# Where each expert's product is weighed and added: VectorE from PSUM, in place of ScalarE and GpSimd

## The chip, the cores and the metric

The kernel runs on the 8 cores of one Trainium2 chip. Each core computes its own share of the output without talking to the others; four cores share one sequence of 1024 tokens and each of them delivers 256 of its rows. The time is the device time of the slowest core in microseconds. A core has five engines, each with its own in-order queue of instructions: TensorE (PE, matmuls; its weight loads are shown as PEld), VectorE (DVE), ScalarE (ACT), GpSimd (POOL) and SyncE (SP, which here issues the DMAs). The engines meet only at semaphores: an instruction waits until a counter has reached a value, and whatever stands behind it in the same queue waits too.

## The reference, cut to what matters

A state-space block (scan) comes first and then four transformer layers with hidden width 128. The second half of each layer is a mixture of 8 experts; every expert is computed for every token and weighed by a router value that is zero for all but two of them:

```python
def _moe(x, wr, wg, wu, wd):
    logits = x @ wr
    probs = jax.nn.softmax(logits, axis=-1)
    topv, topi = jax.lax.top_k(probs, K)            # K = 2
    topv = topv / jnp.sum(topv, axis=-1, keepdims=True)
    comb = jnp.sum(jax.nn.one_hot(topi, E, dtype=x.dtype) * topv[..., None], axis=-2)
    out = jnp.zeros_like(x)
    for e in range(E):                              # E = 8, FF = 256
        h = jax.nn.silu(x @ wg[e]) * (x @ wu[e])
        out = out + comb[..., e:e + 1] * (h @ wd[e])
    return out
...
        res = x
        h = _rms(x, ln2_w[l])
        h = _moe(h, wr[l], wg[l], wu[l], wd[l])
        x = jnp.clip(res + h, -100.0, 100.0)
```

The line `out = out + comb * (h @ wd[e])` is the one that the change is about. The kernel adds each weighed product straight to the residual.

## The kernel before, in words

After the scan the whole program is laid out as a list of slots, built by `make_schedule` from written tables of positions. Each engine walks over the same slots `k` and in each of them does its part of the step that stands there, or that stood there some slots (a lag) ago. So the order on every queue is fixed by the position tables, the lags and the order of the calls within the engine's `for k in range(NS)` loop.

In layers 0 to 2 a layer has 128 slots of attention ("unit": scores, softmax, values of one head and 128 queries) and 32 slots of experts ("gu": gate and up product of one half `fh` of the 256 inner features). The experts' slots run over two chunks `c` of 512 tokens and 8 experts `e` each, two halves per expert. The last layer has 16 such slots with 256 tokens. That makes 56 experts' steps in all: 48 over 512 tokens (four tiles of 128) and 8 over 256 (two tiles).

An expert half passes through these steps, all counted by semaphores:

- TensorE `gate_up(m)`: six matmuls into two PSUM banks (each product is split into a high and a low part, L1752 to L1754). It waits for the low parts of the expert's weights (`s_glo`) and for `half(m-2)` (`s_a`), which frees the banks.
- ScalarE `gate(m)` (L1073): Silu of the one bank. ScalarE also makes the high part of the next weights (`expert_high`, L1113).
- VectorE `half(m)` (L1473): Silu times the other bank. VectorE makes the low part (`expert_low`, L1547).
- Two slots after the expert's second half, TensorE `down(m)` (L1927): 16 products of 128 columns into bank 4 or 5 (`ps_t`), one bank per expert in turn.
- In the same slot ScalarE `weigh_expert` (L1087): four copies of 128x128 from that bank to SBUF (`y_sb`), scaled by the token's router value `comb`. In the same slot GpSimd `add_expert` (L858): one sum of 128x512 into the residual `x`.

The router of a chunk stands at its own slot (`rt`). VectorE runs `router_first` one slot later, ScalarE an Exp (L1096) two slots later, and VectorE `router_rest` (L1511 to L1532, thirteen steps, each waiting for the one before) three slots later. The second chunk's router falls into the experts' slots of the first chunk, and `router_rest` there falls into the slot of the second chunk's first half. In the last layer it falls into the slot of the first half of all.

The next layer's first work is drawn forward into the experts' slots of the second chunk: one RMS norm (L1338 to L1372) and six "qk" items (projections with rotation: L1017 on ScalarE; L646, L650, L1415, L1423 or L1430 on VectorE; four DMAs for the swap of halves). The banks `ps_t`, in which `down` puts its products, are the banks of the attention's transposes (L1869), and the SBUF ring `prob`, of which `y_sb` was the fourth part, is that of its exponentials (L1059).

## Time and profile before

| what | us |
|---|---|
| median of the 3 runs shown | 1391.04 |
| the three runs | 1391.04, 1391.04, 1381.52 |
| the profiled execution | 1382.65 |
| its span on the slowest core, core 2 | 1380.9 |
| spans of the 8 cores | 1374.0 to 1380.9 |
| PE busy | 1270.4 (92%) |
| VectorE busy | 937.1 (68%) |
| ScalarE busy | 987.3 (71%) |
| GpSimd busy | 122.2 (9%) |

The profile is one execution, taken on the slowest core. Its span lacks 1.8 us of the device time. The clock that TensorE was granted is a mean of 0.973 of full speed on that core. In the profile a line of instructions carries the kernel's line number, the tile written and the tiles read; what stands in brackets behind it is the idle time of the engine just before, and what ended it. The experts' slots of layers 0, 1 and 2 lie at about 410 to 503, 772 to 865 and 1135 to 1226 us, those of the last layer at 1348 to 1374 us.

### The profile page before, as it was taken

How to read it: one execution, taken by the hardware profiler on the slowest of the kernel's cores; microseconds unless marked ns; L12 is line 12 of the kernel's file. 1: busy time of each engine (PE TensorE's matmuls, PEld its weight loads, DVE VectorE, ACT ScalarE, POOL GpSimd, SP SyncE). 2: the span in 40 equal slices, each digit the busy share in tenths (PEclk: the TensorE clock that was granted, in tenths of full speed). 3: DMA queues.
4: the chain of work that ended last, by engine and by line, in shares of the span. 5: the costliest groups of instructions: out<-in, count | busy, mean ns of one | idle time of the engine just before them, and what ended most of it. 6: DMA issues, size and time to landing. Idle time of an engine off the chain costs nothing.

```text
span 1380.9 us, 25801 instructions; the slowest of 8 cores (1374.0 to 1380.9 us)
## 1 busy us (share of the span) xinstructions
PE 1270.4 (92%) x8579; PEld 980.8 (71%) x8579; DVE 937.1 (68%) x1925; ACT 987.3 (71%) x2466; POOL 122.2 (9%) x137
## 2 busy tenths in 40 slices
PE   7895889999999989999999999899999999988987
PEld 3653667777778866677777787667777778866766
DVE  6676888876644688887675367788876644657844
ACT  3653888878775678898787566888878765657854
POOL 2341000000002220000000022100000002220001
PEclk9996999999999999999999999999999999989998
DMA  5001121101001231110010013221101001121100
GB/s 180 2 0 35 48 57 45 26 20 30 13 18 43 68 95 45 45 45 22 18 28 7 28 54 90 64 53 43 26 21 24 24 13 43 52 72 39 43 13 28
DMA packets 36226, 55.89 MB, mean 40 GB/s; under 512 B 7808, under 2 KB 17024, under 8 KB 35584
## 3 DMA queue, kind: packets, MB, share of 16 engines
q1 hardware_dynamic: 36096, 54.23, 14.8%
q8 instruction: 72, 1.18, 0.4%
q14 instruction: 58, 0.48, 0.1%
HBM read 32.05 MB, written 0.13 MB: 23 GB/s over the span
## 4 chain that ended last, share of the span: by engine, by line
PE 65%; issue 14%; DVE 11%; ACT 6%; DMA 1%; SPq 1%; POOL 1%; ACTq 0%; DVEq 0%; POOLq 0%
PE ps_o L1892 13%; PE ps_t L1869 12%; PE ps_s L1846 8%; PE ps_s L1848 6%; PE ps_t L1927 5%; PE ps_s L1752 3%; PE ps_s L1753 3%; PE ps_s L1754 3%; PE ps_o L1810 3%; ACT arena L1059 2%; DVE arena L1174 2%; PE ps_s L1853 1%; PE ps_t L1702 1%; PE ps_o L1879 1%; DVE qs L1430 1%
## 5 line engine op out<-in xcount | busy, mean ns | idle before, releaser
L1437 DVE TENSOR_REDUCE negmax<-ps_s 128x1 f32<-128x1024 f32 (+7 forms) x416 | 316.9, 770 | 124.9 <-PE ps_s L1853 122.1
L1036 ACT ACTIVATE arena<-ps_t 128x512 f32<-128x512 f32 (+3 forms) x624 | 294.4, 516 | 122.2 <-PE ps_t L1869 121.5
L1059 ACT ACTIVATE arena<-ps_s,negmax 128x1024 f32<-128x1024 f32 (+7 forms) x416 | 322.2, 775 | 33.9 <-DVE negmax L1437 31.4
L1869 PE MATMUL ps_t<-ident,arena 128*128 128x128 f32 x1920 | 280.7, 274 | 8.2 <-ACT arena L1036 4.0
L1846 PE MATMUL ps_s<-k_hi,qs 128*128 128x512 f32 (+2 forms) x624 | 251.8, 404 | 15.3 <-ACT arena L1059 9.5
L1892 PE MATMUL ps_o<-arena 128*64 128x256 f32 x1920 | 230.2, 384 | 6.3 <-issue 6.2
L1869 PEld LDWEIGHTS ps_t<-ident,arena 128*128 128x128 f32 x1920 | 209.0, 141 | 14.7 <-issue 8.7
L1848 PE MATMUL ps_s<-k_lo,qs 128*128 128x512 f32 (+2 forms) x624 | 214.8, 351 | 0.0
L1892 PEld LDWEIGHTS ps_o<-arena 128*64 128x64 f32 x1920 | 132.0, 136 | 76.1 <-issue 22.9
L1846 PEld LDWEIGHTS ps_s<-k_hi,qs 128*128 128x128 f32 x624 | 118.4, 190 | 72.2 <-issue 54.9
L1473 DVE TENSOR_TENSOR arena<-arena,ps_s 128x512 f32<-128x512 f32 (+1 forms) x112 | 72.4, 647 | 97.3 <-ACT arena L1073 93.1
L1848 PEld LDWEIGHTS ps_s<-k_lo,qs 128*128 128x128 f32 x624 | 118.9, 191 | 12.2
L858 POOL TENSOR_TENSOR x<-x,arena 128x512 f32<-128x512 f32 x48 | 63.7, 1327 | 653.0 <-ACT arena L1087 653.0
L1073 ACT ACTIVATE arena<-ps_s 128x512 f32<-128x512 f32 (+1 forms) x112 | 63.3, 570 | 64.2 <-PE ps_s L1754 64.0
L1752 PE MATMUL ps_s<-h_hi,wg_hi 128*128 128x512 f32 (+1 forms) x224 | 93.0, 415 | 15.7 <-DVE wg_lo L1547 8.9
L1927 PEld LDWEIGHTS ps_t<-arena 128*128 128x128 f32 x832 | 101.5, 193 | 4.2 <-DVE arena L1473 0.2
L1927 PE MATMUL ps_t<-arena 128*128 128x128 f32 x832 | 102.9, 276 | 0.0
L1460 DVE TENSOR_TENSOR arena<-ps_o,r_out 128x256 f32<-128x256 f32 x104 | 43.9, 422 | 75.3 <-PE ps_o L1892 58.4
L1087 ACT ACTIVATE arena<-ps_t,comb 128x128 f32<-128x128 f32 x208 | 59.9, 368 | 48.5 <-PE ps_t L1927 48.5
L1059 ACT ACTIVATION_READ_ACCUMULATOR arena<-ps_s,negmax 128x1 f32 x416 | 93.3, 224 | 0.0
L1853 PE MATMUL ps_s<-causal_b,ident_b 128*128 128x128 bf16 x384 | 88.6, 231 | 0.0
L1753 PE MATMUL ps_s<-h_lo,wg_hi 128*128 128x512 f32 (+1 forms) x224 | 87.2, 389 | 0.0
(218 smaller groups left out, 1829.6 us busy)
## 6 DMA issues: line engine op xcount, KB each, us to landing
arena<-arena SPq DMA_DIRECT2D x328, 64.0 KB, 2.0
arena<-w_gate_up SPq DMA_DIRECT2D x56, 256.0 KB, 2.7
wqkv<-w_attn SPq DMA_DIRECT2D x28, 192.0 KB, 2.5
arena<-w_down SPq DMA_DIRECT2D x4, 1024.0 KB, 6.9
wo<-w_o SPq DMA_DIRECT2D x28, 128.0 KB, 2.1
wlay<-w_layer SPq DMA_DIRECT2D x4, 133.0 KB, 5.6
hT<-u_feat SPq DMA_DIRECT2D x2, 256.0 KB, 4.5
x<-u_tok SPq DMA_DIRECT2D x1, 512.0 KB, 6.8
```

The source lines that it names most:

```text
L1036: act.activation(prob_t[:, quad, p, hh, k0:k1, :], ps_t[:, ch % 2, 0:(k1 - k0) * P].rearrange("p (k n) -> p k n", n=P), ACT.Copy).then_inc ...
L1059: act.activation(prob[:, n % R_PROB, 0:w], scores_of(n, 0, w), ACT.Exp, bias=negmax[:, n % R_ROW:n % R_ROW + 1], accum_out=rowsum[:, n % R ...
L1437: dve.tensor_reduce(negmax[:, n % R_ROW:n % R_ROW + 1], scores_of(n, 0, UNITS[n][6] * P), AX.X, ALU.max, negate=True).then_inc(s_m, 1)
L1473: dve.tensor_tensor(a_t[:, yi % 2, fh, 0:n], sg[:, m % 2, 0:n], bank(m % 2 * 2 + 1)[:, 0:n], ALU.mult)\
L1752: pe.matmul(dst, w_hi, hi, start=True, stop=False)
L1753: pe.matmul(dst, w_hi, lo, start=False, stop=False)
L1846: pe.matmul(dst, q, k_hi[:, g, k0 * P:k0 * P + w], start=True, stop=False)
L1848: ins = pe.matmul(dst, q, k_lo[:, g, k0 * P:k0 * P + w], start=False, stop=not last)
L1853: ins = pe.matmul(scores_of(n, *cols), ident_b[:, :], mask[:, :], start=False, stop=True)
L1869: ins = pe.transpose(ps_t[:, ch % 2, k % CT * P:(k % CT + 1) * P], prob[:, n % R_PROB, k * P:(k + 1) * P], ident[:, :])
L1892: ins = pe.matmul(head_rows(j)[hh * HD:(hh + 1) * HD], v_all[:, kt, g * HD:(g + 1) * HD], prob_t[:, j % 2, :, hh, kt, :], start=(kt == 0), ...
L1927: ins = pe.matmul(bank(4 + yi % 2)[:, t * P:(t + 1) * P], a_t[:, yi % 2, fh, t * P:(t + 1) * P], wd[:, e, fh * P:(fh + 1) * P], start=(fh ...
```

## The change

VectorE takes over both steps. For each of the four (or two) tiles it issues one operation that reads the product from the PSUM bank, multiplies it by the token's router value and adds the residual. ScalarE's `weigh_expert`, GpSimd's sum, the tile `y_sb` and the semaphore `s_yw` go. TensorE's waits on `s_yw` (for a free bank) become waits on `s_ya`, which now counts VectorE's sums. Within a slot, VectorE's calls are put into another order: `expert_low` ahead of `half`, `router_rest` behind both (it stood ahead of the items and of `half`), then the new `add_expert`.

```diff
@@ gpsimd
-            def add_expert(m):
...
-                pool.wait_ge(s_yw, yi + 1)
...
-                pool.tensor_tensor(dst[:, tiles, :], dst[:, tiles, :], y_sb[:, yi % 2, 0:tiles_of(l, 1, c), :], ALU.add)\
-                    .then_inc(s_ya, 1)
@@ scalar
-                if l > 0 and n == first_unit(l) + 3:
-                    act.wait_ge(s_ya, first_gu(l) // 2)
...
-            def weigh_expert(m):
...
-                for t in range(tiles_of(l, 1, c)):
-                    ins = act.activation(y_sb[:, yi % 2, t, :], bank(4 + yi % 2)[:, t * P:(t + 1) * P], ACT.Copy,
-                                         scale=comb[:, c * CT + t, e:e + 1])
-                ins.then_inc(s_yw, 1)
@@ vector
+            def add_expert(m):
+                _, l, c, e, _ = GUS[m]
+                yi, dst = m // 2, stream(l, 1)
+
+                dve.wait_ge(s_dn, yi + 1)
+                dve.wait_ge(s_rv, (ROUTER["rt", l, c] + 1) * N_RV)
+                if e:
+                    dve.wait_ge(s_ya, yi)
+                else:
+                    dve.wait_ge(s_clip, clips_before(l, 1, c) + 1)
+                for t in range(tiles_of(l, 1, c)):
+                    row = dst[:, c * CT + t, :]
+                    ins = dve.scalar_tensor_tensor(out=row, in0=bank(4 + yi % 2)[:, t * P:(t + 1) * P],
+                                                   scalar=comb[:, c * CT + t, e:e + 1], in1=row,
+                                                   op0=ALU.mult, op1=ALU.add)
+                ins.then_inc(s_ya, 1)
@@ vector, the loop over slots
-                ev = side_at(k - 3)
-                if ev and ev[0] == "rt":
-                    router_rest(ev)
                 for ev in items_at(k, 0):
                     multiply(ev)
                 for ev in items_at(k + 1, 1):
                     rotate(ev)
+                if SLOTS[k]["gu_split"] is not None:
+                    expert_low(SLOTS[k]["gu_split"])
                 if main_at(k, "gu"):
                     half(GU[main_at(k, "gu")])
-                if SLOTS[k]["gu_split"] is not None:
-                    expert_low(SLOTS[k]["gu_split"])
+                ev = side_at(k - 3)
+                if ev and ev[0] == "rt":
+                    router_rest(ev)
+                m = main_at(k - LAG_DOWN, "gu")
+                if m and m[4] == 1:
+                    add_expert(GU[m])
@@ tensor
-                        pe.wait_ge(s_yw, first_gu(l) // 2)
+                        pe.wait_ge(s_ya, first_gu(l) // 2)
...
-                    pe.wait_ge(s_yw, yi - 1)
+                    pe.wait_ge(s_ya, yi - 1)
```

The first place is VectorE's queue at the second chunk's router, layer 0. Before, with `router_rest` (its first and last steps shown) ahead of `half` (tile `arena<-arena,ps_s`), then `expert_low` (tile `wg_lo`) and the next slot's `half`:

```order
L1473 TENSOR_TENSOR arena<-arena,ps_s 128x512 [waits s_dn,s_sg]
L1511 TENSOR_REDUCE r<-pe_ 128x4 [waits s_re]
...
L1532 TENSOR_TENSOR comb<-comb,pr 128x32 [waits s_rv]
L1473 TENSOR_TENSOR arena<-arena,ps_s 128x512 [waits s_dn,s_sg,s_rv]
L1547 TENSOR_TENSOR wg_lo<-arena,wg_hi 128x512 [waits s_ghi]
L1473 TENSOR_TENSOR arena<-arena,ps_s 128x512 [waits s_dn,s_sg]
L1338 TENSOR_SCALAR x<-x 128x512 [waits s_ya]
```

The same place with the change; the sums into `x` are the new operations:

```order
L1450 SCALAR_TENSOR_TENSOR x<-ps_t,comb,x 128x128 x3
L1526 TENSOR_TENSOR wg_lo<-arena,wg_hi 128x512 [waits s_ghi]
L1435 TENSOR_TENSOR arena<-arena,ps_s 128x512 [waits s_dn,s_sg]
L1490 TENSOR_REDUCE r<-pe_ 128x4 [waits s_re]
...
L1511 TENSOR_TENSOR comb<-comb,pr 128x32 [waits s_rv]
L1435 TENSOR_TENSOR arena<-arena,ps_s 128x512 [waits s_dn,s_sg,s_rv]
L1450 SCALAR_TENSOR_TENSOR x<-ps_t,comb,x 128x128 [waits s_ya,s_rv,s_dn]
L1450 SCALAR_TENSOR_TENSOR x<-ps_t,comb,x 128x128 x3
L1300 TENSOR_SCALAR x<-x 128x512 [waits s_ya]
```

The thirteen router steps have moved from ahead of the first of two halves to between the two.

The second place is VectorE's queue in the slots where items and experts overlap, layer 0, seven slots before the next layer. Before (`wqk_lo` is a weight split, `qs` an item's low parts):

```order
L1430 TENSOR_TENSOR qs<-arena,qs 64x512
L1473 TENSOR_TENSOR arena<-arena,ps_s 128x512 [waits s_dn,s_sg]
L1538 TENSOR_TENSOR wqk_lo<-wqkv,wqk_hi 128x256 [waits s_qhi]
L1540 SCALAR_TENSOR_TENSOR wqk_lo<-wqkv,wqk_hi 128x128
```

The same with the change:

```order
L1392 TENSOR_TENSOR qs<-arena,qs 64x512
L1435 TENSOR_TENSOR arena<-arena,ps_s 128x512 [waits s_dn,s_sg]
L1450 SCALAR_TENSOR_TENSOR x<-ps_t,comb,x 128x128 [waits s_ya,s_rv,s_dn]
L1450 SCALAR_TENSOR_TENSOR x<-ps_t,comb,x 128x128 x3
L1517 TENSOR_TENSOR wqk_lo<-wqkv,wqk_hi 128x256 [waits s_qhi]
L1519 SCALAR_TENSOR_TENSOR wqk_lo<-wqkv,wqk_hi 128x128
```

Four operations that wait for TensorE's `down` now stand between an expert's half and the work of the next layer's items.

## Rows read from the trace of the kernel before

**Rows 1.** Spans and clocks of the cores: the slowest core.
```profile
core 2: 1380.9 us, clock 0.973
```

**Rows 2.** Windows of layer 0: length, busy us (instructions) of each engine, PE clock, DMA.
```profile
456.00:464.00 8.00, 6.88 (x38) 5.76 (x37) 6.24 (x35) 6.29 (x15) 2.59 (x2) 1.00 0.20 62
487.00:503.00 16.00, 13.82 (x77) 11.85 (x75) 15.24 (x22) 9.01 (x23) 2.95 (x2) 0.89 0.35 92
```

**Rows 3.** Groups by form, 418 to 515 us: busy us, mean ns, idle before.
```profile
L858 POOL TENSOR_TENSOR x<-x,arena 128x512 f32<-128x512 f32 x16 | 21.0, 1313 | 219.5 <-ACT arena L1087 219.5
L1087 ACT ACTIVATE arena<-ps_t,comb 128x128 f32<-128x128 f32 x64 | 18.3, 368 | 13.6 <-PE ps_t L1927 13.6
```

**Rows 4.** By line and by form, whole span: VectorE operations nearest to the new one.
```profile
L1280 DVE SCALAR_TENSOR_TENSOR arena<-arena,rstd x8: 471/482/834, 90.5 to 103.9; 128x256 f32<-128x256 f32 x8
...
L1540 DVE SCALAR_TENSOR_TENSOR wqk_lo<-wqkv,wqk_hi x28: 282/285/1386, 114.5 to 1261.5; 128x128 fp32r<-128x128 f32 x28
...
L1382 DVE TENSOR_TENSOR x<-ps_o,x 128x512 f32<-128x512 f32 x24 | 16.5, 689 | 14.6 <-PE ps_o L1810 14.2
```

**Rows 5.** Timeline of VectorE at layer 0's second router: start, duration.
```profile
456.14 0.19 DVE L1511 TENSOR_REDUCE r<-pe_ 128x4 f32<-128x32 f32 x1 [0.85 <-ACT pe_ L1096]
...
460.08 0.69 DVE L1473 TENSOR_TENSOR arena<-arena,ps_s 128x512 f32<-128x512 f32 x1
...
461.29 0.68 DVE L1473 TENSOR_TENSOR arena<-arena,ps_s 128x512 f32<-128x512 f32 x1
```

**Rows 6.** Timelines of PE and ScalarE at the same place.
```profile
458.35 1.95 PE L1927 MATMUL ps_t<-arena 128*128 128x128 f32 x16
461.42 0.50 PE L1752 MATMUL ps_s<-h_hi,wg_hi 128*128 128x512 f32 x1 [1.12 <-DVE wg_lo L1547]
...
462.92 0.39 PE L1752 MATMUL ps_s<-h_hi,wg_hi 128*128 128x512 f32 x1
...
457.68 1.28 ACT L1073 ACT_TABLE_LOAD   x1
458.98 1.09 ACT L1073 ACTIVATE arena<-ps_s 128x512 f32<-128x512 f32 x2
```

**Rows 7.** Timeline of PE after the longest stall of layer 0's experts.
```profile
495.84 0.51 PE L1752 MATMUL ps_s<-h_hi,wg_hi 128*128 128x512 f32 x1 [2.18 <-DVE wg_lo L1547]
...
496.90 0.63 PE L1753 MATMUL ps_s<-h_lo,wg_hi 128*128 128x512 f32 x1
...
500.30 0.39 PE L1752 MATMUL ps_s<-h_hi,wg_hi 128*128 128x512 f32 x1
```

**Rows 8.** Timeline: a GpSimd sum and the VectorE operation beside it.
```profile
489.65 1.39 POOL L858 TENSOR_TENSOR x<-x,arena 128x512 f32<-128x512 f32 x1 [3.99 <-ACT arena L1087]
489.80 1.39 DVE L1540 SCALAR_TENSOR_TENSOR wqk_lo<-wqkv,wqk_hi 128x128 fp32r<-128x128 f32 x1
```

**Rows 9.** Timeline at the start of layer 1's attention: ScalarE, PE.
```profile
509.77 1.14 ACT L1087 ACTIVATE arena<-ps_t,comb 128x128 f32<-128x128 f32 x4
511.05 0.41 PE L1869 MATMUL ps_t<-ident,arena 128*128 128x128 f32 x2 [1.57 <-ACT arena L1087]
```

**Rows 10.** Timeline at the last layer's router: VectorE, ScalarE, PE.
```profile
1348.85 0.17 DVE L1511 TENSOR_REDUCE r<-pe_ 128x2 f32<-128x16 f32 x1 [0.28 <-ACT pe_ L1096]
...
1350.13 0.38 ACT L1073 ACTIVATE arena<-ps_s 128x256 f32<-128x256 f32 x1
...
1351.97 0.75 DVE L1473 TENSOR_TENSOR arena<-arena,ps_s 128x256 f32<-128x256 f32 x2
1352.53 0.55 PE L1752 MATMUL ps_s<-h_hi,wg_hi 128*128 128x256 f32 x1 [1.63 <-DVE arena L1473]
```

**Rows 11.** Timeline of the last expert: weighing, sum, clip.
```profile
1373.79 0.62 ACT L1087 ACTIVATE arena<-ps_t,comb 128x128 f32<-128x128 f32 x2 [0.57 <-PE ps_t L1927]
1374.49 0.72 POOL L858 TENSOR_TENSOR x_own<-x_own,arena 128x256 f32<-128x256 f32 x1 [0.47 <-ACT arena L1087]
1375.24 0.29 DVE L1338 TENSOR_SCALAR x_own<-x_own 128x256 f32<-128x256 f32 x1 [2.71 <-POOL x_own L858]
```

More of the change, by code:

```diff
@@ L419, in build @@
         a_t = prob[:, 1:3].rearrange("p s (f n) -> p s f n", f=2)
-        y_sb = prob[:, 3].rearrange("p (s t d) -> p s t d", s=2, d=DM)
         SEQP = SEQ + 2 * PAD
@@ L604, in build @@
         s_dn = sem("s_dn")
-        s_yw = sem("s_yw")
         s_ya = sem("s_ya")
@@ L847, in _ @@
                 root(i, tiles_done(i % (NT // 2)))
-            def add_expert(m):
-                _, l, c, e, _ = GUS[m]
-                yi, dst, tiles = m // 2, stream(l, 1), slice(c * CT, c * CT + tiles_of(l, 1, c))
-                pool.wait_ge(s_yw, yi + 1)
-                if e:
-                    pool.wait_ge(s_ya, yi)
-                else:
-                    pool.wait_ge(s_clip, clips_before(l, 1, c) + 1)
-                pool.tensor_tensor(dst[:, tiles, :], dst[:, tiles, :], y_sb[:, yi % 2, 0:tiles_of(l, 1, c), :], ALU.add)\
-                    .then_inc(s_ya, 1)
             for k in range(NS):
-                m = main_at(k - LAG_DOWN, "gu")
-                if m and m[4] == 1:
-                    add_expert(GU[m])
                 if norm_at(k):
@@ L1073, in gate @@
                 act.activation(sg[:, m % 2, 0:n], bank(m % 2 * 2)[:, 0:n], ACT.Silu).then_inc(s_sg, 1)
-            def weigh_expert(m):
-                _, l, c, e, _ = GUS[m]
-                yi = m // 2
-                act.wait_ge(s_dn, yi + 1)
-                act.wait_ge(s_rv, (ROUTER["rt", l, c] + 1) * N_RV)
-                if yi >= 2:
-                    act.wait_ge(s_ya, yi - 1)
-                if m < first_gu(l) + 4:
-                    act.wait_ge(s_t, last_chunk(first_unit(l + 1) - 1) + 1)
-                for t in range(tiles_of(l, 1, c)):
-                    ins = act.activation(y_sb[:, yi % 2, t, :], bank(4 + yi % 2)[:, t * P:(t + 1) * P], ACT.Copy,
-                                         scale=comb[:, c * CT + t, e:e + 1])
-                ins.then_inc(s_yw, 1)
             def router_exp(ev):
@@ L1140, in _ @@
                     router_exp(side_at(k - 2))
-                m = main_at(k - LAG_DOWN, "gu")
-                if m and m[4] == 1:
-                    weigh_expert(GU[m])
         @block.vector
```

## The prediction, made before the changed kernel was run

> **What bounds the kernel now.** I read the cores' spans first: the eight lie close together, so one core stands for all, and I take the slowest, whose span is 1380.9 us at a clock of 0.973 [rows 1]. Next the page's busy shares: PE 92%, ScalarE 71%, VectorE 68%, GpSimd 9%. An average can't price a change that touches only the experts' slots (about 300 us of the span), so I went to windows there. Over most of these slots PE is never idle, and work taken from any other engine is worth nothing. Two places per layer differ. At the second chunk's router PE is busy 6.88 of 8 us [rows 2]. Where the next layer's items overlap the experts, PE is busy 13.82 of 16 us, and VectorE 15.24 of 16 [rows 2]: that is the engine which now gets more work. The groups show what moves: ScalarE's copies wait for PE's down product, GpSimd's sum for ScalarE [rows 3]. GpSimd's 219.5 us of idle time count for nothing; it does nothing else here.
>
> **What moves off ScalarE and GpSimd.** There are 48 sets of four copies and 8 of two. One set of four takes about 1.14 us [rows 9], one of two 0.62 us [rows 11]; one sum of 512 columns about 1.31 us [rows 3]. Most of it hides behind PE. ScalarE's is on a path in one recurring place: at the start of the next layer's attention ScalarE weighs the last expert late, at 509.77, and PE's first transposes, which need that bank, stand idle 1.57 us [rows 9].
>
> **What VectorE gets.** No row shows the new form, with a product from PSUM, a scalar from a column and the residual in place. From below: the same kind of operation over 128 columns with a constant takes 0.285 us (median) [rows 4]. From above: with a column as scalar and 256 columns it takes 0.48 us, 0.83 at worst [rows 4]. A sum from PSUM into the residual over 512 columns takes 0.69 us [rows 4], no longer than VectorE's work from SBUF of that width, so I give PSUM no surcharge. I take 0.34 us for the first tile and 0.26 us for each further one, since back to back the operations overlap: 1.1 us for four, 0.6 for two. The bounds are 0.9 and 4 x 0.48 = 1.9 us. Total: 48 x 1.1 + 8 x 0.6 = 58 us more for VectorE. While PE bounds, this costs nothing: `down` ends 1.95 us after it starts [rows 6], VectorE waits for it with its half already done, is through about 1.1 us later, and the next half can't come before the next six matmuls and ScalarE's Silu. The waits of TensorE for a free bank look two experts back and are covered by the same slack.
>
> The Trainium skill (VectorE: DVE Perf Modes, on the trn2 errata) speaks against reading PSUM: it prices a VectorE operation at 58 cycles plus its columns from SBUF and 120 plus its columns from PSUM. By it the four operations would take, as an estimate, 4 x 248 cycles at 0.96 GHz, 1.03 us, of which 0.26 is for PSUM. The 689 ns row from PSUM [rows 4] doesn't show such a surcharge; the sum would hardly differ.
>
> **The router's new place; the largest term.** In layer 0 `router_rest` runs from 456.14 to 460.08, 3.9 us; then come the two halves at 460.08 and 461.29, and PE, whose down product ended at 460.30, is idle 1.12 us and goes on at 461.42 [rows 5, 6]. Now the first half goes first. But it needs ScalarE's Silu, at 458.98 behind a table load from 457.68 [rows 6]. Without the weighing ahead of it (1.1 us) that load comes about 1 us earlier, the Silu ends near 458.6 and the half near 459.3. So VectorE sits idle where it used to work on the router, and the router runs from 459.3 to 463.2. PE's stall at 460.3 goes: the next gate-up product runs from 460.3 to 461.7. But the product after it needs the second half, now behind the router: ready at 463.9 instead of 462.0. It starts near 464.0, where it started at 462.92 [rows 6]; PE has idled 2.3 us in place of 1.12. Behind that half VectorE now has the sum (1.1 us) and then the clip and norm (some 1.6 us to its variance), and only then the half which the following product needs: near 467.6 instead of 465.1. PE would come there at 467.4 and stands at 467.7, where the run before had it at 466.0. Net +1.7 us. From there on PE has no gap up to the items in either case, so nothing gives it back. It occurs in layers 0, 1 and 2: +5.1 us.
>
> **The clock.** A stall of 2.18 us was followed about 1 us later by matmuls of 0.63 us in place of 0.39, from 496.90 to 500.30 [rows 7]: the clock granted in 487 to 503 is 0.89 [rows 2], that is a fall from the upper level (2.4 GHz) to the lower (1.2). These eight cost 3.4 us for work of half that, so 1.7 us. The stall of 1.12 us was followed by no such fall: the window clock is 1.00 [rows 2]. The new stall of 2.3 us is like the former. Part of a fall would hide behind VectorE's wait, so I charge about 1.2 us where it occurs; it occurs, I guess, in two of three layers: +2.4 us, bounds 0 and 5.1.
>
> **Items and attention's start.** Between items VectorE has six sums to place, but only three in the packed 16 us: +3.3 us. Against this stands the collision with GpSimd. A 128-column operation that otherwise takes 0.285 us took 1.39 beside GpSimd's sum [rows 4, 8]; three such collisions there make about 2.9 us that go. What PE waits for in front of 495.84 is a weight split and a half, and both must be done, so swapping these two gives nothing. Followed through, PE's stall moves by -0.3 to +0.4 us: I take 0. The Trainium skill (SBUF — State Buffer, on its two separate sides) says that VectorE with two SBUF inputs and GpSimd hold a shared pair exclusively, for a whole instruction. The trace agrees: 1.39 us beside 1.39 us [rows 8].
>
> At the attention's start the last sum ends near 509.8, and PE's transposes could start 1.1 us earlier than 511.05 [rows 9]. But the sum stands ahead of a weight split and two row maxima on VectorE, and ScalarE's exponentials wait for these; they end 0.4 us later than before. I take 0 (bounds -1.5 and +1 per layer).
>
> **Last layer.** The router's steps take 3.1 us (1348.85 to 1351.97); the first two halves stand directly behind them and PE waits 1.63 us [rows 10]. Now the first half ends near 1350.9, just behind its Silu (1350.13) [rows 10], the router at 1354.1, the second half at 1354.5. PE wins 1.5 us and then loses about 2.1: +0.6 us. At the very end weighing, sum and clip stood in a chain, 1373.79 to 1375.24 [rows 11]; now 0.6 us: -0.9 us. Together -0.3.
>
> **Sum.** 5.1 + 2.4 + 0 + 0 - 0.3 = +7.2 us, against the profiled execution (1382.65 us, its span 1380.9 and 1.8 around it): 1390. The three runs shown lie at 1381.52 and twice at 1391.04; the profiled one is at the lower level, 8.4 us below the median. I can't tell which level the changed kernel's median takes: 1390 by the lower, 1398 by the upper; I give the middle, 1394.
>
> **Rivals.**
> (A) As above, +4 to +12 us: 55%.
> (B) VectorE becomes the bound among the items: slower by more than 1%. If the new operation costs its upper bound (1.9 us per set) and the collisions weren't what made VectorE late, each of five sums per layer adds 0.8 to 1.9 us, 4 to 9.5 us per layer in layers 0 and 1, with the router's +7: +15 to +26, so 1402 to 1413 by the middle level. For it: 15.24 of 16 us busy [rows 2]. Against: the collisions are visible row by row, and layer 2, whose items are smaller, is spared. It decides from about 1.5 us per set. 15%.
> (C) The gaps close: VectorE's half is ready in time because the Silu comes earlier than I reckon, PE's 1.12 us (x3), the 1.57 us (x2), the end's 0.9 and part of the 2.18 us stalls with their clock falls (3.9 x 2) go: up to -15 us, likelier -3 to -8. By the middle level 1379 to 1384. For it: ScalarE loses work just ahead of the Silu that the router's place hangs on. Against: the order has the second half behind the router whatever the first does. 20%.
> (D) All of it hides and the time stays: the router's shift is taken up by slack that I didn't see. 1383 to 1391. 10%.
>
> **Range and chances.** 1380 to 1407: it takes in A at both levels (1387 to 1403), D, the likelier half of C and the lower part of B. What a measurement of this kernel can tell from no change is about 1%, 14 us. Faster by over 1%: only C's extreme, 0.06. Slower by over 1%: B, and A's edge where all three clock falls and all bounds add, 0.17. Within 1%: 0.77.
>
> **What would show it.** Right: VectorE's router steps in layer 0 starting near 459.3, and behind them a PE stall of 2 to 2.5 us that ends on a half (`arena<-arena,ps_s`); matmuls of 0.63 us after it; a set of four new operations of 1.0 to 1.2 us; no VectorE operation of over 1 us beside GpSimd; the end's clip 0.6 us behind the last down product. Wrong: a PE stall on `wg_lo` or on a half among the items that is longer than 3 us (B); a PE without a stall at the router (C or D); new operations of over 0.4 us each. The sum fails most easily in the clock term, which rests on one kind of event.

## The result and the profile after

The changed kernel is slower: the ratio to the kernel before is 1.0177 [1.0115, 1.0238], a median of 1415.6 us against 1391.0; a second measurement of the same file gave 1.0093 [1.0054, 1.0132]. The forecast was 1394, at most 1407. Ratios, here and below, compare fast executions only; in the slow ones the cores of a die run some per cent longer at a lower granted clock, whatever the kernel. Both ratios are of one file, so what separates them is not the change's own. The list of the changed kernel's cores shows where to look (span, mean granted clock):

```profile
core 3: 1412.7 us, clock 0.946
core 6: 1389.9 us, clock 0.971
...
die 0 (median of its cores): 1403.4 us, clock 0.953
die 1 (median of its cores): 1389.9 us, clock 0.972
```

Die 1 is 13 us above its median of the kernel before (1376.8 us). Die 0 is 26 us above its own (1377.5). The windows of the scan stage say where the rest is. First core 3 of the changed kernel, then its core 6 (length, busy us (instructions) of PE, PEld, DVE, ACT, POOL, PE clock, DMA share, GB/s):

```profile
60.00:80.00 20.00, 20.00 (x60) 11.77 (x58) 7.28 (x16) 7.29 (x29) 5.70 (x8) 0.50 0.01 1
80.00:100.00 20.00, 20.00 (x61) 12.46 (x60) 6.77 (x15) 7.43 (x28) 5.82 (x8) 0.50 0.00 0
```

```profile
60.00:80.00 20.00, 20.00 (x103) 12.35 (x102) 13.44 (x31) 12.37 (x49) 10.24 (x15) 1.00 0.01 1
```

From 60 to 80 us TensorE is busy all the time on both, yet on core 3 it was granted 0.50, the lower of its two levels (1.2 of 2.4 GHz), and did 60 matmuls where core 6 did 103. The change touches no instruction of this stage. PE's first product behind it comes at 140.28 us on core 3, at 113.48 on core 6, and at 112 to 115 us on all eight cores of the kernel before. So a time of this kernel is a sum of two parts: the scan stage, which varies by up to 27 us from one core and execution to the next (here 113.48 to 140.28), and the rest. I call **the rest** the time from that first product (`ps_o<-x,select`) to the end of PE's last row, median of the eight cores. It is the sharper measure: 1256.5 us before (cores 1254 to 1260), 1269.0 with the change (1266 to 1272), and in second profiles of the same two files 1256.7 and 1269.1. **The change itself costs 12.5 us, or 0.9%.**

The engines' totals moved as meant; the page's first part for the changed kernel (core 3), busy us, share, instructions:

```profile
PE 1302.3 (92%) x8579; PEld 1000.1 (71%) x8579; DVE 982.3 (70%) x2133; ACT 934.0 (66%) x2258; POOL 54.3 (4%) x81
```

VectorE gained 45 us, ScalarE lost 53 and GpSimd 68. TensorE, which bounds the kernel, had to gain by it and waits longer instead. The first place is layer 0's second router. VectorE's timeline there (start, duration, in brackets idle time before and what ended it):

```profile
483.32 1.13 DVE L1450 SCALAR_TENSOR_TENSOR x<-ps_t,comb,x 128x128 f32<-128x128 f32 x4 [0.47 <-PE ps_t L1909]
...
486.14 0.69 DVE L1435 TENSOR_TENSOR arena<-arena,ps_s 128x512 f32<-128x512 f32 x1 [1.10 <-ACT arena L1054]
486.75 0.18 DVE L1490 TENSOR_REDUCE r<-pe_ 128x4 f32<-128x32 f32 x1
...
490.20 0.19 DVE L1511 TENSOR_TENSOR comb<-comb,pr 128x32 f32<-128x32 f32 x1
490.43 0.69 DVE L1435 TENSOR_TENSOR arena<-arena,ps_s 128x512 f32<-128x512 f32 x1
```

VectorE idles 1.10 us for ScalarE's Silu, does the first half, then the thirteen router steps up to 490.4, and only then the second half. Meanwhile TensorE waits:

```profile
491.26 0.76 PE L1734 MATMUL ps_s<-h_hi,wg_hi 128*128 128x512 f32 x1 [2.00 <-DVE arena L1435]
491.82 0.63 PE L1735 MATMUL ps_s<-h_lo,wg_hi 128*128 128x512 f32 x1
```

It was 1.12 us before [rows 6]; and the matmuls behind it take 0.63 us, at the lower clock, where those of before took 0.39 [rows 6]. The wait of 2.00 us is the same on all eight cores (2.23 in layer 2), but the lower clock right behind it, in layer 0 of this profile, is core 3's alone. Twelve microseconds on comes the place that I had missed. VectorE and PE of the changed kernel:

```profile
500.12 0.69 DVE L1435 TENSOR_TENSOR arena<-arena,ps_s 128x512 f32<-128x512 f32 x1 [1.14 <-ACT arena L1054]
501.27 1.13 DVE L1450 SCALAR_TENSOR_TENSOR x<-ps_t,comb,x 128x128 f32<-128x128 f32 x4 [0.47 <-PE ps_t L1909]
502.31 0.68 DVE L1354 TENSOR_TENSOR h_lo<-hT,h_hi 128x512 fp32r<-128x512 f32 x1
```

```profile
499.29 1.95 PE L1909 MATMUL ps_t<-arena 128*128 128x128 f32 x16
503.14 0.47 PE L1734 MATMUL ps_o<-h_hi,wqk_hi 128*128 128x512 f32 x1 [1.91 <-DVE h_lo L1354]
```

And the same place in the kernel before (core 2):

```profile
470.16 0.69 DVE L1473 TENSOR_TENSOR arena<-arena,ps_s 128x512 f32<-128x512 f32 x1 [0.39 <-ACT arena L1073]
470.77 0.69 DVE L1392 TENSOR_TENSOR h_lo<-hT,h_hi 128x512 fp32r<-128x512 f32 x1
```

```profile
469.33 1.95 PE L1927 MATMUL ps_t<-arena 128*128 128x128 f32 x16
471.60 0.47 PE L1752 MATMUL ps_o<-h_hi,wqk_hi 128*128 128x512 f32 x1 [0.32 <-DVE h_lo L1392]
```

Before, VectorE made the norm's low part (`h_lo`) right behind the half, beside `down`. Now the sum, which waits for `down` to end, stands ahead of it, and the next layer's first projection, TensorE's very next work, starts 1.91 us behind `down` instead of 0.32. It occurs in layers 0, 1 and 2, on all eight cores. This wait too can be followed by the lower clock. In layer 2 it was, on six of the eight cores; on core 6:

```profile
1208.27 0.47 PE L1734 MATMUL ps_o<-h_hi,wqk_hi 128*128 128x512 f32 x1 [1.91 <-DVE h_lo L1354]
...
1210.12 0.63 PE L1735 MATMUL ps_s<-h_lo,wg_hi 128*128 128x512 f32 x1
1210.55 0.63 PE L1736 MATMUL ps_s<-h_hi,wg_lo 128*128 128x512 f32 x1
```

In layer 2 the same thing occurs once more, with an item's low part (`qs`) behind a sum (PE, core 3):

```profile
1259.46 0.30 PE L1734 MATMUL ps_o<-qs,wqk_hi 128*128 128x128 f32 x1 [1.51 <-DVE qs L1358]
```

### The profile page after: what moved, and what is told of

It is laid out like the page before. It is cut to its first block, busy times and chain, and to the rows that moved or that the text cites. A ratio compares the mean times of both kernels' runs of the same rounds, so it can differ in the third digit from the quotient of the medians.

```text
span 1412.7 us, 25683 instructions; the slowest of 8 cores (1387.9 to 1412.7 us)
## 1 busy us (share of the span) xinstructions
PE 1302.3 (92%) x8579; PEld 1000.1 (71%) x8579; DVE 982.3 (70%) x2133; ACT 934.0 (66%) x2258; POOL 54.3 (4%) x81
## 4 chain that ended last, share of the span: by engine, by line
PE 69%; DVE 14%; issue 9%; ACT 5%; DMA 1%; SPq 1%; POOL 0%; ACTq 0%; DVEq 0%; POOLq 0%
PE ps_o L1874 14%; PE ps_t L1851 12%; PE ps_s L1828 8%; PE ps_s L1830 7%; PE ps_t L1909 4%; PE ps_o L1792 3%; PE ps_s L1734 3%; PE ps_s L1736 2%; PE ps_s L1735 2%; PE ps_t L1684 2%; PE ps_s L1835 2%; ACT arena L1040 2%; DVE arena L1136 2%; DVE qs L1392 2%; DVE negmax L1399 1%
## 5 line engine op out<-in xcount | busy, mean ns | idle before, releaser
L1399 DVE TENSOR_REDUCE negmax<-ps_s 128x1 f32<-128x1024 f32 (+7 forms) x416 | 316.8, 770 | 124.4 <-PE ps_s L1835 121.6
L1019 ACT ACTIVATE arena<-ps_t 128x512 f32<-128x512 f32 (+3 forms) x624 | 294.9, 517 | 123.4 <-PE ps_t L1851 122.9
L1830 PEld LDWEIGHTS ps_s<-k_lo,qs 128*128 128x128 f32 x624 | 119.6, 192 | 12.3
L1435 DVE TENSOR_TENSOR arena<-arena,ps_s 128x512 f32<-128x512 f32 (+1 forms) x112 | 72.2, 647 | 48.5 <-ACT arena L1054 47.6
L1909 PEld LDWEIGHTS ps_t<-arena 128*128 128x128 f32 x832 | 102.0, 193 | 4.3 <-DVE arena L1435 0.2
L1736 PE MATMUL ps_s<-h_hi,wg_lo 128*128 128x512 f32 (+1 forms) x224 | 87.2, 389 | 0.0
L1392 DVE TENSOR_TENSOR qs<-arena,qs 64x512 fp32r<-64x512 f32 (+2 forms) x120 | 73.8, 615 | 7.8 <-ACT qs L1007 4.9
```

The lines of the kernel that those rows point to most:

```text
L1019: act.activation(prob_t[:, quad, p, hh, k0:k1, :], ps_t[:, ch % 2, 0:(k1 - k0) * P].rearrange("p (k n) -> p k n", n=P), ACT.Copy).then_inc ...
L1399: dve.tensor_reduce(negmax[:, n % R_ROW:n % R_ROW + 1], scores_of(n, 0, UNITS[n][6] * P), AX.X, ALU.max, negate=True).then_inc(s_m, 1)
L1736: return pe.matmul(dst, w_lo, hi, start=False, stop=True)
L1830: ins = pe.matmul(dst, q, k_lo[:, g, k0 * P:k0 * P + w], start=False, stop=not last)
L1909: ins = pe.matmul(bank(4 + yi % 2)[:, t * P:(t + 1) * P], a_t[:, yi % 2, fh, t * P:(t + 1) * P], wd[:, e, fh * P:(fh + 1) * P], start=(fh ...
```

## The experiments

The measure is the rest as above, and its stages, each a median of the eight cores of one profile: the experts of layers 0, 1 and 2 (from a layer's first gate-up product to the next attention's first transposes), the attention of layers 1 and 2 together, and attention and experts of the last layer together.

| kernel | ratio [95%] | rest | ex. 0 | ex. 1 | ex. 2 | att. 1+2 | last |
|---|---|---|---|---|---|---|---|
| before | | 1256.5 | 100.8 | 100.9 | 111.9 | 523.2 | 124.0 |
| before, again | 1.0004 [0.9972, 1.0035] | 1256.7 | 100.1 | 100.8 | 111.5 | 523.2 | 124.1 |
| changed | 1.0177 [1.0115, 1.0238] | 1269.0 | 102.4 | 102.7 | 117.0 | 525.4 | 124.6 |
| changed, again | 1.0093 [1.0054, 1.0132] | 1269.1 | 103.0 | 103.2 | 115.5 | 525.1 | 124.4 |
| router back | 1.0093 [1.0061, 1.0124] | 1261.9 | 100.9 | 102.8 | 114.8 | 525.1 | 122.3 |
| order only | 1.0109 [1.0027, 1.0190] | 1271.3 | 104.9 | 104.8 | 117.0 | 523.1 | 125.1 |
| sums later | 1.0054 [1.0013, 1.0095] | 1263.9 | 102.2 | 103.4 | 113.9 | 524.0 | 124.8 |
| split router | 1.0049 [1.0021, 1.0077] | 1265.3 | 102.0 | 104.1 | 114.5 | 525.2 | 122.0 |
| router back, sums later | 1.0014 [0.9972, 1.0055] | 1258.1 | 101.4 | 102.7 | 110.7 | 524.4 | 122.9 |
| split router, sums later | 1.0023 [0.9998, 1.0048] | 1260.8 | 103.2 | 103.6 | 111.2 | 524.0 | 122.1 |
| last layer alone | 0.9985 [0.9947, 1.0023] | 1258.2 | 100.8 | 100.8 | 112.9 | 523.0 | 123.7 |
| layer 2 and last | 0.9984 [0.9938, 1.0029] | 1254.5 | 99.3 | 100.9 | 110.8 | 523.4 | 123.4 |
| last, split first | 0.9941 [0.9895, 0.9986] | 1254.7 | 100.8 | 100.9 | 111.7 | 523.1 | 122.5 |
| layer 2 and last, split first | 0.9960 [0.9919, 1.0001] | 1254.4 | 100.1 | 100.8 | 110.9 | 523.5 | 122.7 |

What the columns leave of a rest is layer 0's attention, 295.8 to 297.0 us. Each row is one profile. The two doubled kernels repeat their rest within 0.2 us, but that is not the whole noise: the kernel that sums on VectorE in the last layer alone has a rest of 1258.2, 1.7 us above before, and all of it lies in stages that its edit doesn't touch. So I take a rest as good to some 2 us and a stage to 1 or 1.5. The changed kernel, the order alone and the repairs lie further apart than that; the rests of the four kernels at the end of the table don't differ from before by more.

**The changed kernel again**, unchanged.

> The changed kernel as it is, timed again. Theory P (parts): the change costs 10 to 14 us by its own work on every core (router's place 1.5 to 2.4 us per layer, VectorE's wait for the down product ahead of h_lo 1.6 us per layer, some 1 us more where attention starts), and the rest of the 24.5 us between the medians is TensorE's clock in the scan stage, whose instructions are the same, and which differs from execution to execution; then the time is 1395 to 1400 where no core's clock falls there for long, up to 1417 where one does, and the end of the scan stage (PE's first product with the selection) lies anywhere from 113 to 140 us. Rival B (by the build): the changed kernel always spends 120 to 140 us in its scan stage on at least one core, and the time stays at 1408 to 1417.

Measured: the scan stage ran from 112.2 to 130.1 us over the cores, the rest was 1269.1. The change's own cost is reproduced, the long scan stages sit on other cores, and the fastest execution took 1391.6 us, so rival B falls.

**The kernel before again**, unchanged.

> The kernel before, unchanged, as a measure of what comparisons of the same program give. Theory P: ratio 1.000 within +-0.005; the scan stage of single cores may lie at 120 us and above here too, since TensorE's clock there differs from execution to execution; the experts' stages at 99 to 101, 99 to 101 and 111 to 115 us. Rival B (a long scan stage comes with the builds that were changed): all 8 cores at 112 to 116 us.

Measured: 112.4 to 115.3 us of scan on six cores, but 138.9 on core 6 and 130.6 on core 7. Core 6, same columns as above:

```profile
60.00:80.00 20.00, 20.00 (x60) 12.27 (x57) 6.72 (x16) 7.55 (x30) 5.71 (x8) 0.50 0.01 1
```

The kernel before has the slow scan too, so the build doesn't decide it. What does decide it on a given core stays open.

**Router back.** The changed kernel, `router_rest` again ahead of the items:

```diff
+                ev = side_at(k - 3)
+                if ev and ev[0] == "rt":
+                    router_rest(ev)
                 for ev in items_at(k, 0):
                     multiply(ev)
...
                     half(GU[main_at(k, "gu")])
-                ev = side_at(k - 3)
-                if ev and ev[0] == "rt":
-                    router_rest(ev)
```

> The changed kernel with router_rest back in its old place, ahead of the items and of the half; expert_low stays ahead of half and the sums stay on VectorE. Theory P: the stall on a half behind the second router (2.0 us, matmuls of 0.63 us behind it) goes and one of about 1.1 us on wg_lo or a half comes back; 1.5 to 2.4 us less per layer in three layers, 4 to 7 us less than the changed kernel; the stall of 1.9 us on h_lo stays. Rival R (the router's place costs nothing by itself, only the sums do): no change against the changed kernel.

Measured: the rest falls by 7.2 us to 1261.9, a little more than the 4 to 7 expected. Of this 2.3 us are in the last layer, which the expectation left out, and about 3.5 in the experts of layers 0 to 2. PE's timeline on core 4 shows what goes and what stays:

```profile
463.55 0.47 PE L1734 MATMUL ps_s<-h_hi,wg_hi 128*128 128x512 f32 x1 [1.61 <-DVE arena L1435]
...
475.29 0.47 PE L1734 MATMUL ps_o<-h_hi,wqk_hi 128*128 128x512 f32 x1 [1.91 <-DVE h_lo L1354]
```

The wait for `h_lo` is unmoved at 1.91 us, so the two are separate costs. In layer 1 nothing is won (102.8 for 102.7 us): there the lower clock follows the `h_lo` wait on all eight cores. The router's stall is 1.61 us where it was 1.12. VectorE now starts the router's steps behind a sum that has waited for `down` (core 4):

```profile
457.40 1.13 DVE L1450 SCALAR_TENSOR_TENSOR x<-ps_t,comb,x 128x128 f32<-128x128 f32 x4 [0.47 <-PE ps_t L1909]
458.44 0.18 DVE L1490 TENSOR_REDUCE r<-pe_ 128x4 f32<-128x32 f32 x1
```

**Order only.** The kernel before, ScalarE and GpSimd still weighing and adding, with the new order of `expert_low`, `half`, `router_rest`:

```diff
-                ev = side_at(k - 3)
-                if ev and ev[0] == "rt":
-                    router_rest(ev)
...
+                if SLOTS[k]["gu_split"] is not None:
+                    expert_low(SLOTS[k]["gu_split"])
                 if main_at(k, "gu"):
                     half(GU[main_at(k, "gu")])
-                if SLOTS[k]["gu_split"] is not None:
-                    expert_low(SLOTS[k]["gu_split"])
+                ev = side_at(k - 3)
+                if ev and ev[0] == "rt":
+                    router_rest(ev)
```

> The kernel before with the new order of VectorE's calls (expert_low, half, router_rest), weighing and sums where they were. Theory P: the stall behind the router is there too. ScalarE still weighs ahead of the Silu, so the first half comes about 1 us later than in the changed kernel, the router and the second half too: PE stands about 3 us on a half; no sum stands ahead of the norm. 1.5 to 3 us more per layer, 4 to 9 us above the kernel before (ratio 1.003 to 1.006); no stall on h_lo above 0.5 us. Rival R: no change. Rival B predicts a scan stage of 112 to 116 us on all cores, as this is built from the kernel before.

Measured: 1271.3, 14.8 us above before: more than the 4 to 9 expected, and more than the whole change. PE, core 4:

```profile
466.18 0.47 PE L1752 MATMUL ps_s<-h_hi,wg_hi 128*128 128x512 f32 x1 [3.16 <-DVE arena L1473]
...
476.57 0.47 PE L1752 MATMUL ps_o<-h_hi,wqk_hi 128*128 128x512 f32 x1 [0.32 <-DVE h_lo L1392]
```

With ScalarE's weighing still ahead of the Silu, the half and the router behind it come later still: 3.16 us of stall. The wait for `h_lo` is the old 0.32, and the two attentions stand at 523.1 as before. So the order belongs to the loss at the router, and the sums to `h_lo` and to the attention. The parts don't add up: 14.8 us for the order alone and 5.4 for the router back make 20.2, against 12.5 for both, as the work that leaves ScalarE shortens the stall that the order makes (3.16 to 2.00 us).

**Sums later.** The changed kernel, the sum one slot later and behind `norm_low`:

```diff
-                if norm_at(k):
-                    norm_squares(*norm_at(k))
                 ev = side_at(k - 2)
                 if ev and ev[0] in ("tr", "selh"):
                     norm_low(ev)
+                m = main_at(k - LAG_DOWN - 1, "gu")
+                if m and m[4] == 1:
+                    add_expert(GU[m])
+                if norm_at(k):
+                    norm_squares(*norm_at(k))
...
-                m = main_at(k - LAG_DOWN, "gu")
-                if m and m[4] == 1:
-                    add_expert(GU[m])
```

> The changed kernel with each expert's sums issued one slot later on VectorE: behind norm_low and the row maximum, ahead of norm_squares and the items' low parts. By then the down product is finished, so VectorE doesn't wait for it. Theory P: the stall on h_lo (1.9 us) falls to 0.5 us or less, 1.6 us less per layer in three layers, some 4 to 6 us less than the changed kernel; the stall behind the router stays at about 2 us. Against it: the last expert's sum ends later, so PE's first transposes of the next layer, which wait for it, could start up to 1 us later. Rival W (not the wait but VectorE's 1.1 us of work makes h_lo late): the stall on h_lo stays above 1 us.

Measured: 1263.9, a fall of 5.1 us. VectorE and PE, core 4:

```profile
473.41 0.68 DVE L1354 TENSOR_TENSOR h_lo<-hT,h_hi 128x512 fp32r<-128x512 f32 x1
474.01 1.12 DVE L1450 SCALAR_TENSOR_TENSOR x<-ps_t,comb,x 128x128 f32<-128x128 f32 x4
```

```profile
474.24 0.47 PE L1734 MATMUL ps_o<-h_hi,wqk_hi 128*128 128x512 f32 x1 [0.32 <-DVE h_lo L1354]
...
512.58 0.41 PE L1851 MATMUL ps_t<-ident,arena 128*128 128x128 f32 x2 [2.37 <-DVE x L1450]
```

The missed wait is gone (0.32), and layer 2's wait of 1.51 us for `qs` with it; rival W is out. The price is at the end of the layer, where the last sum now comes a slot later and holds the bank that the attention's first transposes need: 2.37 us, where it was 1.65 in the changed kernel (at 541.00 us of core 3) and 1.57 before [rows 9]. In layers 0 and 1 price and gain cancel: their experts take 102.2 and 103.4 us, where the changed kernel took 102.4 and 102.7. The 5.1 us come from layer 2 (3.1, or 1.6 beside the second profile) and from the two attentions (1.4 or 1.1); what is left is within the noise. Three waits of 1.6 us make 4.8 as well, but that is chance.

**Split router.** The changed kernel, the router's first seven steps behind the half and its last six one slot later, behind the next half, so that no half has all thirteen ahead of it:

```diff
                 if ev and ev[0] == "rt":
                     router_rest(ev)
+                ev = side_at(k - 4)
+                if ev and ev[0] == "rt":
+                    router_last(ev)
```

> The changed kernel with router_rest cut in two: its first seven steps (about 2.1 us) where the change puts them, the other six (about 1.8 us) one slot later, behind the second half. Theory P: the second half is ready near 1.9 us earlier than in the changed kernel, PE's stall behind the router (2.0 us) falls to 0.3 us or less and with it the clock fall; PE stays about 1.4 us ahead of the kernel before up to the tr product, where the wait for h_lo still takes 1.6 us. 2 to 3.5 us less per layer than the changed kernel in three layers, in the last layer 1 to 2 us less; 7 to 12 us in all. Rival N (the norm behind the router, not the router, is what makes the halves late): the stall moves by one product and stays above 1 us.

Measured: 1265.3. PE, core 5:

```profile
481.62 0.47 PE L1756 MATMUL ps_s<-h_hi,wg_hi 128*128 128x512 f32 x1 [1.94 <-DVE arena L1435]
...
488.77 0.47 PE L1756 MATMUL ps_o<-h_hi,wqk_hi 128*128 128x512 f32 x1 [1.91 <-DVE h_lo L1354]
```

The stall has moved one product on and is 1.94 in place of 2.00, as rival N said: in layers 0 and 1 nothing is won, and my 7 to 12 us were wrong. The 3.7 us that the rest fell by are in layer 2 (a stage that varied by 1.5 us between two profiles of one kernel) and in the last layer.

**Both repairs together**, with the router back and with the router split; their edits are those above.

> The changed kernel with both repairs: router_rest in its old place, the sums one slot later. Theory P, by the two runs of one repair each: at the end of the experts' slots of layers 0 and 1 PE 0 to 1 us behind the kernel before, in layer 2 1 us ahead to 0.5 behind, in the last layer 3 us ahead: -4 to +1 us against the kernel before, ratio 0.997 to 1.001. Rival A (VectorE's extra 1.1 us per expert delays the items): PE falls 1 to 2 us behind in every layer from the items on, ratio 1.003 or more.

> The changed kernel with router_rest cut in two (as above) and the sums one slot later. Theory P: no stall above 0.5 us behind the router and none on h_lo; PE ahead of the kernel before by about 1 us at the end of each of the three layers' experts and by about 2 to 3 us in the last: 4 to 7 us below the kernel before, ratio 0.995 to 0.997. Rival A: the gain at the router is given back among the items, where VectorE is busy nearly all the time; ratio 1.000 or above.

Measured: 1258.1 and 1260.8. The first is 10.9 us below the changed kernel; the single repairs gave 7.2 and 5.1, together 12.3. Against the kernel before 1.6 us are left, and the ratio of 1.0014 can't be told from 1. In the second my theory fell: 4.3 us above before in place of 4 to 7 below, a ratio as rival A said. In layer 0 PE still waits 1.94 us behind the router, and 2.37 or 2.82 us at the attention's start. PE on core 5 of the first kernel shows this last stall, at the start of layer 1's attention:

```profile
509.19 0.66 PE L1851 MATMUL ps_t<-ident,arena 128*128 128x128 f32 x2 [2.82 <-DVE x L1450]
```

**The last layer alone, and layer 2 with it.** The kernel before, VectorE summing only from layer 3, and only from layer 2 (there one slot later). The core of the edit, the same on ScalarE and GpSimd with `<`:

```diff
+                m = main_at(k - LAG_DOWN, "gu")
+                if m and m[4] == 1 and m[1] >= 3:
+                    add_expert(GU[m])
```

> The kernel before, with VectorE's sums in the last layer alone (order of calls as before, the sum behind expert_low); ScalarE and GpSimd keep layers 0 to 2. Theory P (the gain of the change lies in the last layer, and all losses in the router's place, the norm's wait and the attention's start of layers 0 to 2): the eight experts' slots of the last layer get 2.5 to 3.5 us shorter, everything ahead of them stands as before, ratio 0.998. Rival L (the last layer's gain seen with the router in its old place came from the clock or from what stood in the layers ahead): under 1 us, ratio 1.000.

> The kernel before, with VectorE's sums in layer 2 and the last layer, each one slot later and behind the norm's low part, the router in its old place. Theory P: layer 2's experts within 1 us of the kernel before, the start of the last layer's attention 0 to 1 us later, the last layer 2.5 to 3.5 us shorter: ratio 0.996 to 0.999. Rival M (what is left to pay with both repairs comes with every layer that VectorE sums in): layer 2 and the way from it to the last layer pay 2 us more, ratio 1.000.

Measured: 1258.2 and 1254.5. In the first my theory fell: its last eight experts took 24.9 to 25.8 us (before 25.0 to 25.8), not 2.5 to 3.5 less. PE's `down` products of neighbouring experts, kernel before (core 2), then the last layer alone (core 3):

```profile
1363.74 1.05 PE L1927 MATMUL ps_t<-arena 128*128 128x128 f32 x8
1366.35 1.05 PE L1927 MATMUL ps_t<-arena 128*128 128x128 f32 x8
```

```profile
1360.07 1.05 PE L1947 MATMUL ps_t<-arena 128*128 128x128 f32 x8
1362.57 1.05 PE L1947 MATMUL ps_t<-arena 128*128 128x128 f32 x8
```

The pitch of an expert (from one `down` to the next) was 2.61 us here (2.53 to 2.61 among the last five) and is 2.50, both at a granted clock of 1.00. That is not the gain that I expected.

**The same with the weight split ahead of the half**, in the layers that VectorE sums in:

```diff
+                g = main_at(k, "gu")
+                early = g and g[1] >= 3
+                if SLOTS[k]["gu_split"] is not None and early:
+                    expert_low(SLOTS[k]["gu_split"])
+                if g:
+                    half(GU[g])
+                if SLOTS[k]["gu_split"] is not None and not early:
+                    expert_low(SLOTS[k]["gu_split"])
```

> The kernel before, with VectorE's sums in the last layer alone and, there alone, the weight split (wg_lo) ahead of the half; the router in its old place. VectorE's sums in the last layer without this order gave nothing (24.9 to 25.8 us from its first expert's product to the end, beside 25.0 to 25.8), the changed order with ScalarE's weighing nothing either (26 to 27). Theory Q (both are needed: ScalarE's weighing and the split behind the half each hold the pitch of one expert at 2.5 us and more, where TensorE alone needs 2.3): pitch 2.3 us with no idle time of TensorE, last layer 22 to 24 us, everything ahead of it unchanged, ratio 0.998. Rival R (the 22 to 24 us of the kernels with the router back came from what layers 0 to 2 leave behind): pitch 2.5, ratio 1.000.

> The same with layer 2 added: VectorE's sums one slot later and behind the norm's low part in layer 2 and the last layer, the weight split ahead of the half in both, the router in its old place. Theory Q: last layer 22 to 24 us, layer 2's experts 110 to 112 us (before 111 to 115), ratio 0.996 to 0.998. Rival R: last layer 25, ratio 0.999 to 1.000.

Measured: 1254.7 and 1254.4. PE in the first (core 0):

```profile
1362.09 1.05 PE L1951 MATMUL ps_t<-arena 128*128 128x128 f32 x8
1364.39 1.05 PE L1951 MATMUL ps_t<-arena 128*128 128x128 f32 x8
```

The pitch is 2.30 us, on all eight cores once the clock is at 1.00, and the eight experts take 23.6 to 24.4 us, at the upper end of the 22 to 24 that I expected. The changed kernel has this pitch too wherever the clock is 1.00, but loses the gain again to the router's place. Order only had 2.30 and 2.74 in turn. So it takes both: the weighing off ScalarE, and the split ahead of the half.

What is shown for this version is 1.3 us in the last eight experts (24.2 for 25.5), one thousandth of the time. Its ratio, 0.9941 [0.9895, 0.9986], is the best of the table, but the rest is only 1.8 us below before and accounts for under a quarter of it. No stage behind the scan explains the remainder, and the next version, with the same rest, got 0.9960 [0.9919, 1.0001]. It is the version that I would keep, for the 1.3 us and not for the ratio.

## Why the prediction was wrong, point by point

Two steps failed, and they did different things: the level of the whole put the number outside its range, and the sum's cost on VectorE, put at nothing, is the error in the mechanism.

- **"While PE bounds, this costs nothing" was the step that failed.** It followed the sum to the next expert's half, which has slack, and not to what else stands behind it in VectorE's queue. Behind the sum at one place per layer stands `h_lo`, with no slack: PE starts 1.91 - 0.32 = 1.6 us later there, in all three layers and on all cores. In layer 2 `qs` does the same, 1.51 us. The prediction asked that question of the router's steps and of the items, and skipped the norm between them.
- **What it cost.** Forecast were 7.2 us and measured 12.5. It is tempting to add three waits of 1.6 us to the 7.2 and get 12.0, but the stages don't bear it out. Forecast were 2.5 us per layer of experts (1.7, and on average 0.8 for the clock), 0 for the attentions and -0.3 for the last layer. Changed less before, as means of their two profiles each, are 2.2 and 2.1 us in layers 0 and 1, 4.6 in layer 2, 2.0 in the two attentions and 0.5 at the end; another 0.9 us in layer 0's attention is within the noise. In layers 0 and 1 the size came out right by luck: PE is 3.1 us late behind the `h_lo` wait, and 4.0 to 4.7 where the clock fell, and gets part of it back before the layer ends. The missed cost shows in layer 2 and in the attentions.
- **The router's new place** was right in mechanism in layers 0 and 1. Forecast were steps that start behind a late Silu and a stall of 2.3 us ending on a half: there are 1.10 us of idle VectorE, and 2.00 us, ending on `arena` L1435. Two products on PE is 1.5 us late there, without a fall of the clock; 1.7 was forecast. But "nothing gives it back" fails in layer 2. Before, PE waited a second time there, ten microseconds behind the first stall (core 2):

```profile
1198.21 0.50 PE L1752 MATMUL ps_s<-h_hi,wg_hi 128*128 128x512 f32 x1 [0.93 <-DVE wg_lo L1547]
```

With the change that second wait is gone, and where the clock didn't fall PE is 0.1 us ahead. So the term is about 3 us in place of 5.1. That taking the router back removed 7.2 us, close to the forecast 7.5 with the clock, is chance too: 2.3 of it are in the last layer.

- **The clock.** A stall of 2.00 us was followed by matmuls of 0.63 us, as forecast, but not on every core. I guessed two layers of three. Over three layers and eight cores the first profile has a fall within 2 us behind the router's stall in 4 places of 24, the second in 15 of 24; before, in two profiles, there is none. It costs 0.9 us in layers 0 and 1 and 1.6 in layer 2, where I took 1.2. What I didn't have at all are falls behind the `h_lo` wait, 9 and 6 of 24, at some 1.5 us each. What picks the core stays open.
- **Items.** The collisions with GpSimd are gone, as forecast, and rival B, a bound VectorE, is excluded: VectorE's share rose only from 68 to 70%, and no stall among the items is longer than 3 us. In layer 2, though, the items cost 1.51 us where I took 0: a sum ahead of `qs`, the failed step a second time.
- **The attention's start.** I took 0, with bounds of -1.5 and +1. PE's stall at the start stayed (1.50 to 1.65 us, before 1.57 on most cores), and the two attentions together took 2 us longer (525.4 and 525.1 against 523.2). With the order alone it is 523.1, so the sums cause it. At 1 us per layer it is the upper bound. Most of it is one wait (PE, core 3):

```profile
544.49 0.41 PE L1851 MATMUL ps_t<-ident,arena 128*128 128x128 f32 x2 [0.80 <-ACT arena L1019]
```

This wait is 0.7 to 0.8 us in both attentions and on all cores of the changed kernel and of the one with the router back; it is 0.33 at most before and with the order alone, and 0.16 at most with the sums later. ScalarE is late there because it waits for the row maxima, which stand behind the sum in VectorE's queue. The prediction had seen that queue and had the maxima 0.4 us later, but no loss from it.

- **The price of the new operation** was forecast at 1.1 us per set of four. The group's median of one is 343 ns, a set takes 1.12 to 1.13 us, a pair 0.61. The estimate of 1.03 us by the Trainium skill (VectorE: DVE Perf Modes, on the trn2 errata) is 8% short of the set. For the sum neither price matters.
- **The last layer** was forecast at -0.3 us; attention and experts there took 0.3 to 0.6 longer. The stalls came at 0.21 and 1.83 us in place of one of 1.63. Behind them the first pitch, partly at the lower clock, was 3.3 to 4.2 us on five cores, where before it was 2.4 to 3.3. Then the pitch fell to 2.30, a gain of some 0.3 us per expert that I hadn't seen and that hid this larger loss behind the router. On cores 6 and 7, where the clock granted to the last experts was 0.81, the pitch is 2.67 and nothing is gained. The end's clip comes 0.64 us behind the start of the last sum, as said.
- **The level.** I saw two levels 8 us apart among three runs, didn't ask where they came from, and took the middle as if they were all there were. They come from the scan stage's clock on single cores, and reach 27 us there. That, and not the 5 us missed, put the first median outside the range: 1415.6 less 5 is still above 1407. In the second measurement the ratio was 1.0093, a change of under 1%, which the chances held likeliest. Of the rivals, A has the true mechanism of the router with a term missing. C, closed gaps, came in one place only, the end: weighing, sum and clip took 1.45 us from start to start before [rows 11], and 0.64 now.

Layer 2 lost 3.6 to 5.5 us. On cores whose clock didn't fall behind these waits its experts took 113.8 us, some 2 us more than before: `h_lo` (1.6) and `qs` (1.5), less what is given back. On the others they took 117 to 118, with at least two falls of the clock behind the router's stall or those waits. Not shown is what `expert_low` ahead of `half` does alone in layers 0 and 1; in layer 2 it made no difference (110.8 and 110.9 us).

## What to carry over

When a step moves to another engine's queue, list what stands behind it there up to the next place with slack, and ask of each whether the engine that bounds the kernel wants it next: an instruction that waits for the end of a product must not stand ahead of what the following product reads. Then look for the one stage in which all of the move's parts pay, here the last layer (1.3 us), and change that alone. And where runs of one kernel differ by more than the effect, find the stage that differs, and measure the others without it. Last, when the missed terms seem to add up to the measured total, set forecast and result side by side stage by stage: here the total agreed and the stages didn't.

## What was unexpected in the hardware

TensorE can be held at 0.50 of its clock for 51 us (54.3 to 105.5 us of core 3) while it is busy 20.00 of 20 us, on some cores of an execution and not on others, with the same program: 60 matmuls in 20 us against 103. And a stall of about 2 us is followed by the lower clock on one core and not on its neighbour: in 4 of 24 places in one profile of a kernel, in 15 of the same 24 in the next.
